# Fourth block and shared rows in every strip, paired stores, and second readings in the first slots

### What does this kernel compute?

```python
x = x + conv3x3(sign(group_norm(x)), sign(w0))      # clip's gradient part aside
h = w_in @ group_norm(x)                            # 64 -> 256 channels
h = irfft2(rfft2(h, 8x8 patches) * fft_params)      # filter in 8 x 8 patches
h = depthwise_conv3x3(h, w_dw)                      # 9 taps a channel
a, b = split(h)                                     # 128 + 128 channels
x = x + w_out @ (gelu(a) * b)
```

### What does the change do?

Strips 0 to 59 all have the fourth block of copies, and strips 0 to 41 the shared rows. Up to strip 55 the results are stored a group at a time (two transfers of 256 KB in an odd slot) instead of a strip at a time (two of 128 KB in every slot). Of the second readings of groups 16 to 31, three come ahead of the main loop, two in each of slots 0 to 2, and one in slots 3, 5, 9, 13, 17, 21 and 25; before, they were in slots 0, 1 and all even slots to 26. Signs move from odd to even slots, one slot ahead.

```diff
-STAT_LEAD, SIGN_LEAD, CONV_LEAD, STEP_LEAD = 36, 21, 19, 1
+SIGN_LEAD, CONV_LEAD, STEP_LEAD = 22, 19, 1
+PAIRED_STORES = N - 8
-FIRST_STATS = STAT_LEAD // 2
+FIRST_STATS = X_RING + 3
+SLOTS_STATS = {0: (19, 20), 1: (21, 22), 2: (23, 24), 3: (25,), 5: (26,), 9: (27,), 13: (28,), 17: (29,), 21: (30,), 25: (31,)}
...
-ORDER = "BBBBBABABA"
-FOURTH_ORDER = "BBBBABBBA"
+ORDER = "BBBBABBBA"
 SHARED_ORDER = "BBBBaBaBaBAA"
 def fourth_copy(n):
-    return FOURTH <= n < TAIL
+    return n < TAIL
...
-    if t % 2 == 1 and t + SIGN_LEAD < N:
+    if t % 2 == 0 and 0 <= t < N - SIGN_LEAD:
         out["sign"] = (t + SIGN_LEAD) // 2
...
+            def store_group(g):
+                sp.wait_ge(result_done, 2 * g + 2)
+                for p in range(2):
+                    sp.dma_start(rows_in(out, p, 2 * g, 2), group_x(g)[64 * p:64 * p + 64]).then_inc(stored[g % X_RING], 16)
...
                 if real(t - 2):
                     lower_rows(t - 2)
+                if t < FIRST_FRAMES:
+                    load_stat(work["stats"][0] + STAT_RING)
                 if real(t - 1):
                     upper_rows(t - 1)
-                if real(t - 4):
+                if t < FIRST_FRAMES:
+                    load_stat(work["stats"][1] + STAT_RING)
+                if real(t - 4) and t - 4 < PAIRED_STORES:
+                    if t % 2:
+                        store_group((t - 4) // 2)
+                elif real(t - 4) and t < LAST:
                     store(t - 4)
...
             lower_rows(LAST)
+            store(LAST - 4)
             store(TAIL)
...
             sign_part(STRIPS // 2 + 1)
+            stat_part(X_RING)
             keep_turned(USES[-1, "T"])
+            stat_part(X_RING + 1)
             spread_part(0, USES[-1, "S0"])
...
             keep_spectrum(0, USES[-1, "D"])
+            stat_part(X_RING + 2)
...
+                if t < FIRST_FRAMES:
+                    stat_part(work["stats"][0])
                 if "mean" in work:
                     mean_part(work["mean"])
...
                     keep_pixels(t - 1, 1, 0)
+                if t < FIRST_FRAMES:
+                    stat_part(work["stats"][1])
```

More of the change, by code:

```diff
@@ L47 @@
 TAIL = N - 4
-FOURTH = N - STAT_LEAD - 2
 FOURTH_TAP = 5
@@ L77, in vector_ops @@
 def vector_ops(n):
-    fourth = fourth_copy(n)
-    taps = {"A": iter([tap for tap in A_TAPS if not fourth or tap != FOURTH_TAP]), "B": iter(range(SEED_TAP + 1, ADDED_TAP)),
+    taps = {"A": iter([tap for tap in A_TAPS if tap != FOURTH_TAP]), "B": iter(range(SEED_TAP + 1, ADDED_TAP)),
             "a": iter(SHARED_TAPS)}
     rows = {"A": (0, PS), "B": (0, PS), "a": (SHARED_ROW, PS - SHARED_ROW)}
-    order = SHARED_ORDER if shared(n) else FOURTH_ORDER if fourth else ORDER
+    order = SHARED_ORDER if shared(n) else ORDER
     return [(int(which == "B"), next(taps[which]), *rows[which]) for which in order]
@@ L124, in side_work @@
         out["step"] = t + STEP_LEAD
[L125 to L130, removed]
-    if t % 2 == 1 and t + SIGN_LEAD < N:
+    out["stats"] = SLOTS_STATS.get(t, ())
+    if t % 2 == 0 and 0 <= t < N - SIGN_LEAD:
         out["sign"] = (t + SIGN_LEAD) // 2
@@ L375, in upper_rows @@
                     for room in range(5):
-                        sp.wait_ge(stored[room], 128)
+                        sp.wait_ge(stored[room], 64)
                 elif n >= BAND_RING:
@@ L389, in load @@
                 if g >= X_RING:
-                    sp.wait_ge(stored[g % X_RING], 64 * (g // X_RING))
+                    sp.wait_ge(stored[g % X_RING], 32 * (g // X_RING))
                 for p in range(2):
@@ L403, in _ @@
                 load(g)
-            for g in range(X_RING, X_RING + STAT_RING):
+            for g in range(X_RING, FIRST_STATS + STAT_RING):
                 load_stat(g)
+            def store_group(g):
+                sp.wait_ge(result_done, 2 * g + 2)
+                for p in range(2):
+                    sp.dma_start(rows_in(out, p, 2 * g, 2), group_x(g)[64 * p:64 * p + 64]).then_inc(stored[g % X_RING], 16)
             def store(n):
@@ L421, in _ @@
                     load((t + 26) // 2)
-                for g in work.get("stats", ()):
+                for g in work["stats"] if t >= FIRST_FRAMES else ():
                     if g + STAT_RING < GROUPS:
@@ L433, in _ @@
             for k in range(X_RING):
-                uses = (GROUPS - 1 - k) // X_RING + 1
-                sp.wait_ge(stored[k], 64 * uses - (32 if k == (GROUPS - 1) % X_RING else 0))
+                landed = sum(32 if 2 * g < PAIRED_STORES else 64 for g in range(k, GROUPS, X_RING))
+                sp.wait_ge(stored[k], landed - (32 if k == (GROUPS - 1) % X_RING else 0))
             sp.wait_ge(last_stored, 64)
```

### Where does the old version spend its time?

The page is one execution under the profiler, slowest core; times in us unless marked ns, Lnnn a source line. Parts: engine busy times, 40 slices in busy tenths (PEclk is TensorE's granted clock), DMA queues, the critical chain, the costliest instruction groups (busy, mean ns, idle before and its releaser), DMA issues.

```text
span 930.8 us, 18524 instructions; the slowest of 8 cores (927.4 to 930.8 us)
## 1 busy us (share of the span) xinstructions
PE 894.1 (96%) x6831; PEld 529.9 (57%) x6831; DVE 822.7 (88%) x760; ACT 700.2 (75%) x1027; POOL 718.4 (77%) x376
## 2 busy tenths in 40 slices
PE   1989999999999999999999999999999999999997
PEld 0346655655655655655566566656666666666641
DVE  0664999999998999999999999999998989898997
ACT  4746788788778788878778777887778777777761
POOL 0001588889888889889889988998889888888875
PEclk9999999999999999999999999999999999999998
DMA  9918678777878877767888998877788888888764
GB/s 196 218 27 186 131 165 187 173 173 157 177 166 186 179 164 174 170 149 179 189 201 193 202 201 196 190 171 183 173 198 189 199 191 203 192 194 200 179 153 105
DMA packets 130397, 164.29 MB, mean 177 GB/s; under 512 B 18740, under 2 KB 101252, under 8 KB 130308
## 3 DMA queue, kind: packets, MB, share of 16 engines
q1 hardware_dynamic: 130020, 162.99, 78.8%
q10 hardware_dynamic: 288, 0.13, 0.0%
HBM read 25.96 MB, written 16.78 MB: 46 GB/s over the span
## 4 chain that ended last, share of the span: by engine, by line
PE 84%; DVE 5%; SPq 4%; DMA 3%; ACT 2%; issue 2%; POOL 1%; DVEq 0%; ACTq 0%; POOLq 0%
PE fresh L857 26%; PE sums L872 21%; PE mixed_h L844 13%; PE side L904 6%; PE side L829 6%; PE side L811 3%; DVE sums L1080 3%; PE side L823 3%; PE side L803 3%; DMA band<-plane 2%; PE sums L803 1%; SPq L392 1%; PE sums L811 1%; SPq L362 1%; SPq L360 1%
## 5 line engine op out<-in xcount | busy, mean ns | idle before, releaser
L1080 DVE SCALAR_TENSOR_TENSOR sums<-plane,w_dw_sb,sums 128x1024 f32<-128x1024 f32 (+1 forms) x506 | 594.1, 1210 | 51.6 <-ACT sums L641 44.8
L463 POOL TENSOR_TENSOR filtered<-copied_h,gains 128x1024 f32<-128x1024 f32 x121 | 287.1, 2373 | 34.7 <-ACT copied_h L603 31.0
L857 PEld LDWEIGHTS fresh<-sq,filtered 128*128 128x128 f32 x2032 | 245.8, 191 | 96.6 <-ACT plane L614 49.9
L857 PE MATMUL fresh<-sq,filtered 128*128 128x128 f32 x2032 | 292.3, 287 | 1.0 <-ACT plane L614 1.0
L872 PE MATMUL sums<-band,diagonals 96*32 96x512 f32 (+2 forms) x2064 | 228.3, 582 | 2.6 <-DMA band<-plane 2.2
L614 ACT COPY plane<-fresh 128x512 f32<-128x512 f32 x254 | 149.5, 589 | 43.6 <-PE fresh L857 39.2
L479 POOL TENSOR_TENSOR gate<-second,gate 128x1024 f32<-128x1024 f32 x63 | 149.1, 2367 | 9.3 <-ACT gate L661 0.8
L483 POOL TENSOR_TENSOR X<-projected,X 128x512 f32<-128x512 f32 x62 | 79.7, 1286 | 97.0 <-ACT projected L673 97.0
L470 POOL TENSOR_TENSOR second<-product,second 128x1024 f32<-128x1024 f32 x63 | 150.5, 2390 | 2.9 <-DVE second L1080 2.9
L844 PE MATMUL mixed_h<-w_in_sb,spectra 64*128 64x256 f32 x1024 | 145.2, 402 | 2.0 <-ACT spectra L597 1.1
L603 ACT COPY copied_h<-mixed_h 128x1024 f32<-128x1024 f32 x121 | 121.5, 1004 | 31.8 <-PE mixed_h L844 31.7
(11 more groups left out here) (100 smaller groups left out, 711.2 us busy)
## 6 DMA issues: line engine op xcount, KB each, us to landing
band<-plane SPq DMA_DIRECT2D x756, 130.0 KB, 2.5
band<-plane SPq DMA_DIRECT2D x136, 129.8 KB, 2.4
X<-in_x SPq DMA_DIRECT2D x64, 256.0 KB, 5.4
result<-X SPq DMA_DIRECT2D x126, 128.0 KB, 2.5
stat_x<-in_x SPq DMA_DIRECT2D x32, 256.0 KB, 5.9
X<-plane SPq DMA_DIRECT2D x12, 130.0 KB, 2.5
filtered<-in_w SPq DMA_DIRECT2D x1, 288.0 KB, 6.3
sq<-in_square SPq DMA_DIRECT2D x2, 64.0 KB, 6.7
```

The lines of the kernel that those rows point to most:

```text
L463: nc.gpsimd.tensor_tensor(filtered[:, u % UNITS, :, :], copied_h[:, u % 2, :, :], gains[:, :].unsqueeze(1).broadcast_to([128, 4, 2 * HID]) ...
L857: last = nc.tensor.matmul(bank[:, r, :], filtered[:, u % UNITS, 2 * (r % 2) + r // 2, HID * c:HID * c + HID], to_pixels, start=True, stop= ...
L1080: nc.vector.scalar_tensor_tensor(out=goes, in0=window(n, c, tap, row, rows), scalar=w_dw_sb[:, c, tap:tap + 1], in1=there, op0=ALU.mult, o ...
```

### What were the times without the change?

| | before |
|---|---|
| median of 3 runs | 932.61 us (932.36 to 982.65) |
| profiled execution, its own time | 932.6 us |
| its span in the profile (slowest core) | 930.8 us |
| TensorE busy | 894.1 us (96%) |
| VectorE busy | 822.7 us (88%) |
| ScalarE busy | 700.2 us (75%) |
| GpSimd busy | 718.4 us (77%) |
| sync engine's queue: packets, MB, share | 130020, 162.99, 78.8% |
| TensorE's share of the chain that ended last | 84% |

### Faster or slower?

The edit cost 0.85% of the run time.

The changed kernel took 941.81 us in the median of 4 runs (939.36 to 1045.23), against 933.36 (932.36 to 982.65) for the kernel before in its 4 runs. The ratio is 1.0085, 95% interval 1.0054 to 1.0117: slower by 0.85%, where 0.9% faster was forecast.

The account below looks back on a forecast made before the run. TensorE was taken to set the pace in strips 0 to 25; 10.9 us saved there less 2.5 us lost at the start gave a net gain of 8.4 us, so 924.2 us, range 919 to 931.5.

Parts of the forecast that it names:

- 10.9 us saved on TensorE: Strips 0 to 25: tap 5 in a shared TensorE pass saves 0.42 us a strip, 10.9 us off the path.
- 2.5 us lost at the start: First strip's copies: four more issues ahead (2.3 us) and second readings crowding in, estimated to cost 2.5 us.
- the three short operations more: Early strips: VectorE gets three short operations and can bear it, as in strips 26 to 41 (77.14 of 80 us).
- The step that failed: Early steady slots: four more copies a strip, 0.58 us issue each, offset by paired stores and moved readings; no stall.
- The strongest way to slower: Copies a microsecond late in 26 early slots, giving 950 us; no own chance, slower by over 2% had 0.04.

### Why was the prediction wrong?

The forecast was 924.2 us, from 10.9 us saved on TensorE and 2.5 us lost at the start; the kernel took 941.81. In what follows a slot is one step of the main loop, one strip. A second reading is the 512 KB of input that is read once more for the means of images 2 and 3, and the lower rows are the third of the three shifted blocks, the four copies that a strip's taps wait for last.

The saving was right as work of TensorE. The taps of an early strip fell from 3.57 to 3.15 us, early slots without a stall are 13.31 us long instead of 13.73, and VectorE bears the three short operations more, as was said (822.3 us busy, before 822.7). With the second readings cut to an eighth of their bytes the taps were busy for 217.2 us instead of 228.3, and the kernel took 924.7 us. That this is close to the forecast is in part luck. Slots 5 to 31 became 7.6 us shorter there (364.2 instead of 371.8 in the median of the cores) and not 10.9, with small stalls left and slot 30 longer by 0.65; and the start, with 0.4 us, didn't cost the 2.5 us.

The step that failed is "the queue stands about where strips 26 to 41 have it, whose DMA share is 0.87 to 0.91; I expect no stall in the steady slots". A mean share was read as if it told whether a copy comes in time. Strips 26 to 41 never have a second reading in the queue; the early ones do. The main cause of the slower time is the order of the sync engine's issues. Four more copies a strip, 0.63 us apart, and the two issues of a reading, 2.1 us, make that engine late, behind a wait for the padding row of every fourth strip that it had before as well (up to 4.4 us, before 4.0). So the lower rows of strip 4 start to be issued 4.8 to 5.8 us before their matmuls should begin, where it was 10.1 to 11.2 before. In four slots a 512 KB reading stands directly ahead of such copies, and on the worst core they landed 6.02 and 6.84 us after issue, where the median is 2.7. TensorE waits: on that core slots 5 to 31 add up to 374.4 us, 11.35 of them in these four stalls, against 371.8 before. Issuing the reading behind these copies, with nothing else changed, removed the long slots and brought the ratio to the kernel before from 1.0085 to 0.9992.

Both parts are needed. With the fourth copies left out of the early strips the same readings stalled nothing (ratio 1.0019, of which the later start is a part); with the readings nearly empty, but issued as late, the same fourth copies stalled little (0.9909); with the fourth copies nearly empty, but still issued, the stalls stayed (1.0043, at a mean DMA share of 0.76). So it is issue time of the one and queued bytes of the other, not the mean load of the DMA engines. For the 6 us around a wait the engines are full in both kernels (a share of 1.09 and 1.10, at 232 and 226 GB/s), which a mean hides: 512 KB at that rate is 2.3 us by estimate, the greater part of the 3.3 us by which 6.0 exceeds 2.7. Moving four of the readings to slots without the padding row's wait gave 1.0015, and with a reading in every even slot such slots stalled too; so that wait may add to the lateness, but isn't a condition of it.

The Trainium skill, DMA: Bandwidth & Descriptors, section "Queues, rings and completion order", says that the sync engine's transfers go into a row of rings and that each DMA engine takes their descriptors in ring order. The trace agrees: with 4.8 to 6.0 us left to the matmuls of strip 4, TensorE waited 0.75 to 2.48 us at them where a full reading stood ahead of the copies, and not at all where it was cut to an eighth.

The start was mis-sized: 2.5 us forecast, 5.2 measured (the first add of a result on GpSimd moved from 112.2 to 117.4 us in the median of the cores). ScalarE waits there for a reading issued behind 12 copies, which lands after 5.75 us. With the readings small that add was at 112.6, with the fourth copies left out of the early strips at 113.6, so the same pair is at work. Issuing the later readings behind the lower rows left it at 117.5.

The strongest way to slower, "the copies land a microsecond late in each of the 26 early slots, because second readings and paired stores fall into the same odd slots", had the kind of mechanism, and the time 950. It was four slots of 26, the delay ran from 0.2 to over 4 us, and the paired stores weren't its cause: with them and without the early fourth copies there was no stall. Without them, and with a reading in every even slot, it was worse (the kernel with the fourth block and the shared rows as its only change: 1.024). It was taken as unlikely on the strength of the mean share.

What the forecast didn't have at all is the spread between cores. The same four stalls are 3.8 us in sum on one core and 11.35 on another, and the metric takes the worst. Part of that is the clock: on the worst core two waits of 2.06 and 2.13 us were followed by taps of 4.91 us instead of 3.15, at a granted clock of 0.66 over the first, so partly at 1.2 GHz. The Trainium skill, TensorE: Matmul & The Clock Gate, section "Part 1: The HAM clock gate (the 'warmup' mystery)", describes a gate on the array's clock that passes half of the pulses in one of its two states, set by how busy the engine has been. The rows agree in that each drop stands behind a wait; but waits of 1.98, 2.06 and 2.48 us in the same kernel had no drop behind them, so which wait is followed by one stays open.

Still open: the paired stores seem to cost something late in the kernel. Slots 47, 51, 55 and 59 are up to 1.2 us longer each than before, 0.4 to 2.9 us together by core, and much the same in every kernel with paired stores, but hardly in the one without; this wasn't tried by itself.

### What carries over to other kernels?

Where one engine issues all transfers, read its order of issue, not the mean DMA share: for each copy that a matmul waits for, find when it is issued, what stands directly ahead of it in the queue and how many microseconds are left. Put large transfers that nobody waits for behind the small ones that are waited for; here that order was worth 0.9% with no byte or issue saved, and the small copies came earlier as well. And a prediction for eight cores needs the worst core: a stall near the edge comes out differently on each.

### What did the runs show of the hardware that was not expected?

A copy of 130 KB lands in 2.7 us in the median and in 6.0 to 6.8 behind a 512 KB reading; in 5.3 where the DMA engines are busy only 0.76 of the time in the mean, but full in the 6 us of the wait. Waits of TensorE as short as 2.06 to 2.14 us were followed by a lower clock on one core or another in three places of the changed kernel, while three others of 1.98, 2.06 and 2.48 us were not.
